# The third and fourth attention layers of a two-block perceiver written as one skewed pipeline over 32 tiles, with K and V of the third computed once for all heads and the rotation of the fourth done token by token

## The chip, the cores and the metric

One core of one Trainium2 chip runs the whole program. The metric is the device time of one execution in microseconds; the kernel before takes 1379.98 us (median of 3 runs, 1374.47 to 1382.54).

## What is computed

x has 64 sequences of 32 tokens of 256 floats. Six layers are added to it in turn, each on a layer norm of x: cross attention, sign attention, a mixture of 12 experts, then gather attention (here the **third layer**), rotary attention (the **fourth layer**), and a mixture of 8 experts. The change is about the third and fourth layers, cut here to what matters:

```python
def _L1_xattn_ref(q, kv, Wq, Wkv, Wc):              # third layer, kv: 257 rows of context a sequence
    qp = jnp.einsum('bld,ed->ble', q, Wq)
    scores = jnp.einsum('bld,bmd->blm', qp, kv)
    idx = jnp.argmax(scores, axis=-1)
    mem = jnp.take_along_axis(kv, idx[..., None], axis=1)
    mkv = jnp.einsum('bld,ed->ble', mem, Wkv)       # 16 numbers of K and 16 of V a token,
    mk, mv = jnp.split(mkv, 2, axis=-1)             # the same for all 16 heads
    logits = jnp.einsum('bhld,bmd->bhlm', qh, mk) * scale
    out = jnp.einsum('bhlm,bmd->bhld', softmax(logits), mv)
    return jnp.einsum('bld,ed->ble', out, Wc)

def _L1_attn_ref(x, Wq, Wk, Wv, Wo):                # fourth layer, causal, 16 heads of 16
    q, k = _rope(q), _rope(k)                       # pairs (x1, x2) -> (x1 cos - x2 sin, x1 sin + x2 cos)
    probs = softmax(where(causal, -inf, q k^T * attn_scale))
    return jnp.einsum('bse,he->bse', probs v, Wo)
```

## The kernel before

Tokens lie in 16 tiles of 128 (four sequences a tile). Every engine runs a program written out in order; semaphores (`s[...]`, counted per tile) tie the engines together. In each of the four attention layers, numbered k = 0 to 3, one **step** of `attention_step` does a different stage for each of several tiles. `tiles_of(k, st)` names them: normalised next `tf`, in the third layer looked up `tc`, projected `ta`, scored `tb`, weighed with V `tv`, projected out `to`. `attention_pair` runs layers k and k + 1 after one another and lets a few of their steps alternate.

The third layer (k = 2): TensorE transposes the normalised tile (XN into XT), multiplies by Wq, and scores the queries against 257 context rows (CXT, a 1028 KB transfer a tile). VectorE finds the best row (`look_up`), GpSimd gathers it (MEM), TensorE transposes it into CT and multiplies by Wk and Wv, whose 16 columns the host has repeated 16 times, so that K and V come out 256 wide. ScalarE copies K (QK) and V (VS). VectorE spreads K over the heads (`spread_k`: two multiplications with a mask, 128x1024 each, into KB), so that one product with KB gives the scores of every head. Softmax is two VectorE passes and an exponential on ScalarE. V goes to DRAM (v_rows) and comes back in four pieces (VB). PR holds probabilities, PT their transpose, OS and OT the heads' output and its transpose; Wo gives the layer's output, which VectorE adds to X.

The fourth layer (k = 3): Wq, Wk and both with swapped columns (Wqs, Wks) give four 128x256 products with the channel on the partitions. VectorE multiplies them by cosine and sine (`rotate`, RT), GpSimd adds the two (QK), VectorE spreads K over the heads, and TensorE scores. All of this lies in one step. The step also prepares the router of the following experts (XNA, Wr, `stats_all`).

What sets the order on TensorE in the fourth layer, and the wait in it that follows K:

```python
order = (score, transpose_out, transpose_router, transpose_x, transpose_probs, project_qk, project_out, route_logits,
         project_v, weigh_v)
def score():
    if live(tb, mid):
        wait(pe, "kb", k, tb + 1)
```

After the last experts, `final_step` mixes two expert rows a token (GY), projects them by Wf and stores the tile. SyncE issues there, tile by tile, the store of `out` and then the load of GY four tiles on.

## Time and profile before

| | |
|---|---|
| median of 3 runs | 1379.98 us |
| the profiled execution | 1370.75 us, of which span 1369.0 us |
| TensorE busy | 1167.6 us (85%) |
| VectorE busy | 651.5 us (48%) |
| ScalarE busy | 384.8 us (28%) |
| GpSimd busy | 295.4 us (22%) |
| mean granted clock | 0.94 of full speed |

The span is the time from the first instruction to the last, on the one core. A share over the whole program mixes six layers with different limits, so the rows further down are read stage by stage. PE is TensorE, PEld its weight loads, DVE is VectorE, ACT ScalarE, POOL GpSimd, SPq the queue of transfers that SyncE issues.

### The profile page before, as it was taken

What the parts mean: (1) busy time and instruction counts of PE and PEld (TensorE: products, weight loads), DVE (VectorE), ACT (ScalarE), POOL (GpSimd) and SP (SyncE); (2) the same over time, 40 slices, a digit from 0 to 9 for tenths busy, and PEclk for the clock granted to TensorE, in tenths of its full rate; (3) what the DMA queues carried; (4) which work ended last, traced back from release to release, by engine and by line L of the source; (5) the groups of instructions that cost most, each with busy time, mean ns of one, the idle gap of its engine ahead of it and who ended that gap; (6) DMA issues with size and microseconds to landing.
All of it is one profiled execution on the core that took longest, in us unless ns stands there. A gap on an engine that the chain in (4) does not pass through costs nothing.

```text
span 1369.0 us, 28927 instructions
## 1 busy us (share of the span) xinstructions
PE 1167.6 (85%) x10760; PEld 970.5 (71%) x10760; DVE 651.5 (48%) x1621; ACT 384.8 (28%) x1026; POOL 295.4 (22%) x348
## 2 busy tenths in 40 slices
PE   4998669997999999999778898777878279999976
PEld 3776445657999999999646565565656269999974
DVE  3777753472222222222368886655555733233224
ACT  2444331122222222222123332111212124444421
POOL 2112431302222222222111111111111023333310
PEclk9999888998999999999889999998888679999999
DMA  4322332004350155202545551111011053414315
GB/s 164 79 63 55 95 87 91 23 10 164 106 177 32 36 196 163 105 32 82 180 176 199 170 176 38 26 29 32 26 34 32 12 182 101 147 51 130 118 59 154
DMA packets 88899, 131.15 MB, mean 96 GB/s; under 512 B 44992, under 2 KB 72640, under 8 KB 83904
## 3 DMA queue, kind: packets, MB, share of 16 engines
q1 hardware_dynamic: 77248, 101.00, 23.8%
q0 software_dynamic: 8640, 23.60, 5.0%
q10 hardware_dynamic: 2880, 4.75, 1.0%
q8 instruction: 87, 1.43, 0.4%
q14 instruction: 44, 0.36, 0.1%
HBM read 103.37 MB, written 25.95 MB: 94 GB/s over the span
## 4 chain that ended last, share of the span: by engine, by line
PE 68%; DVE 14%; DMA 7%; issue 5%; ACT 3%; POOL 2%; SPq 1%; ACTq 0%; DVEq 0%; POOLq 0%
PE bank L1493 27%; PE bank L1502 13%; PE bank L1222 9%; DVE KB L893 6%; PE bank L1215 5%; DMA MEM<-in_ctx_rows,row 3%; PE bank L1229 2%; PE bank L1415 2%; PE bank L1430 2%; PE bank L1421 2%; PE bank L1247 2%; PE bank L1361 2%; POOL QK L534 1%; DMA GY<-y_rows 1%; DMA RT<-xn_rows,idx_from 1%
## 5 line engine op out<-in xcount | busy, mean ns | idle before, releaser
L1493 PE MATMUL bank<-XT,W 128*128 128x128 f32 x3312 | 387.2, 277 | 0.0
L1493 PEld LDWEIGHTS bank<-XT,W 128*128 128x128 f32 x3312 | 380.6, 194 | 0.1
L1158 DVE SCALAR_TENSOR_TENSOR HB<-bank,W,GS 128x128 f32<-128x128 f32 x414 | 126.2, 347 | 281.2 <-PE bank L1493 281.2
L1502 PE MATMUL bank<-W,HB 128*128 128x256 f32 x828 | 192.0, 379 | 0.0
L694 ACT ACTIVATE GS<-bank,W 128x128 f32<-128x128 f32 x414 | 129.2, 363 | 195.6 <-PE bank L1493 195.6
L555 POOL DMA_INDIRECT y_rows<-YS,idx_to x82 | 83.1, 1013 | 400.9 <-DVE YS L1166 396.9
L1502 PEld LDWEIGHTS bank<-W,HB 128*128 128x128 f32 x828 | 151.2, 190 | 17.2
L604 ACT COPY XT<-bank 128x256 f32<-128x256 f32 x146 | 54.5, 373 | 279.3 <-PE bank L1215 279.1
L893 DVE TENSOR_TENSOR KB<-QK,cst 128x1024 f32<-128x1024 f32 (+1 forms) x96 | 96.2, 1043 | 50.5 <-POOL QK L534 28.7
L547 POOL DMA_INDIRECT RT<-xn_rows,idx_from x82 | 79.7, 972 | 109.5 <-DVE idx_from L1065 80.9
L1166 DVE TENSOR_TENSOR YS<-bank,b 128x256 f32<-128x256 f32 x82 | 34.8, 425 | 141.5 <-PE bank L1502 141.5
L498 POOL TENSOR_TENSOR rstd<-var,minus_half 128x1 f32<-128x1 f32 x64 | 41.2, 644 | 271.2 <-DVE var L766 271.2
L1215 PE MATMUL bank<-cst,XN 128*128 128x128 f32 x160 | 37.7, 323 | 39.3 <-DVE XN L1181 17.8
L1361 PE MATMUL bank<-VB,PT 128*32 128x68 f32 x2048 | 45.9, 232 | 23.6 <-ACT PT L604 10.6
L1361 PEld LDWEIGHTS bank<-VB,PT 128*32 128x32 f32 x2048 | 34.9, 112 | 40.7 <-issue 27.0
L604 ACT COPY OT<-bank 128x256 f32<-128x256 f32 x48 | 17.9, 372 | 154.8 <-PE bank L1215 154.8
L1215 PEld LDWEIGHTS bank<-cst,XN 128*128 128x128 f32 x160 | 21.3, 161 | 50.0 <-DVE XN L1181 23.7
L1247 PE MATMUL bank<-KB,QK 128*32 128x256 f32 x512 | 47.8, 471 | 5.0 <-DVE KB L893 4.2
L770 DVE TENSOR_SCALAR XN<-X,mv,rstd 128x256 f32<-128x256 f32 x64 | 38.3, 599 | 24.8 <-POOL rstd L498 24.8
L502 POOL TENSOR_TENSOR rstd_all<-var_all,minus_half 128x1 f32<-128x1 f32 x32 | 18.4, 576 | 141.4 <-DVE var_all L781 141.2
L1245 PE MATMUL bank<-causal_bf,ident_bf 128*128 128x512 bf16 x16 | 7.5, 467 | 46.9 <-DVE KB L893 46.9
L1215 PE MATMUL bank<-cst,RT 128*128 128x128 f32 x164 | 32.5, 281 | 16.5 <-DMA RT<-xn_rows,idx_from 16.5
(180 smaller groups left out, 1594.3 us busy)
## 6 DMA issues: line engine op xcount, KB each, us to landing
W<-in_W SPq DMA_DIRECT2D x12, 1542.0 KB, 6.7
CXT<-in_ctxT SPq DMA_DIRECT2D x16, 1028.0 KB, 5.6
W<-in_W SPq DMA_DIRECT2D x9, 1028.0 KB, 5.0
W<-in_W SPq DMA_DIRECT2D x12, 768.0 KB, 6.4
v_rows<-VS SPq DMA_DIRECT2D x64, 136.0 KB, 1.7
VB<-v_rows SPq DMA_DIRECT2D x256, 34.0 KB, 2.0
GY<-y_rows SPq DMA_DIRECT2D x32, 256.0 KB, 2.9
W<-in_W SPq DMA_DIRECT2D x9, 512.0 KB, 4.9
```

Source lines behind the costliest of these rows:

```text
L547: nc.gpsimd.indirect_dma_start(out=XS[:, t % XR, :], out_offset=None, in_=xn_rows[m], in_offset=bass.IndirectOffsetOnAxis(ap=idx_from[:, t ...
L555: nc.gpsimd.indirect_dma_start(out=y_rows[m], out_offset=bass.IndirectOffsetOnAxis(ap=idx_to[:, tile:tile + 1], axis=0), in_=YS[:, t % 2, ...
L604: return nc.scalar.copy(out_, in_)
L694: last = nc.scalar.activation(GS[:, par, i, :], bank[1 + par][:, i * P:(i + 1) * P], ACT.Gelu if m == 0 else ACT.Identity, bias=bias)
L893: nc.vector.tensor_tensor(KB[:, u, c, 0:n, :], src.unsqueeze(1).to_broadcast([P, n, P]), m_.unsqueeze(2).to_broadcast([P, n, P]), ALU.mult ...
L1158: last = nc.vector.scalar_tensor_tensor(out=HB[:, u, 2 * r + i, :], in0=bank[3 + par][:, i * P:(i + 1) * P], scalar=bias, in1=GS[:, par, i ...
L1215: last = nc.tensor.transpose(dst[:, c * P:(c + 1) * P], src[:, c * P:(c + 1) * P], ident)
L1222: last = mm(dst[:, j * P:(j + 1) * P], w[:, c, j * P:(j + 1) * P], src[:, c, :], start=(c == 0), stop=(c == C2 - 1))
L1247: last = mm(bank[4][32 * b:32 * b + 32, c * HC * T:(c + 1) * HC * T], QK[:, u, c, 32 * b:32 * b + 32], KB[:, u, c, :, 32 * b:32 * b + 32], ...
L1361: last = mm(bank[6][32 * b:32 * b + 32, g * 4 * VE:(g + 1) * 4 * VE], PT[:, u, g, 32 * b:32 * b + 32], VB[:, u, b, :, g * VE:(g + 1) * VE] ...
L1493: last = mm(bank[bk][:, i * P:(i + 1) * P], W1[:, u, col:col + P], XT[:, u, c, :], start=(c == 0), stop=(c == 1))
L1502: last = mm(dst, HB[:, 1 - u, j, :], W2[:, 1 - u, j * D:(j + 1) * D], start=(j == 0), stop=(j == 2 * R - 1))
```

## The change

The third and fourth layers leave `attention_step` and get step functions of their own on every engine, `gather_layer(st)` and `rotary_layer(st)`, where `st - n` is the tile of a stage that runs n steps behind the first. `late_pair` runs them through one count of steps, the fourth layer 16 behind the third.

- Skew. In the third layer the look-up (`st - 1`), gathered row (`st - 2`), score (`st - 3`), softmax (`st - 4`), weighing (`st - 5`) and output (`st - 7`) lie in different steps; in the fourth the projection, the rotation (`st - 1`), its transposes (`st - 2`) and the scores (`st - 3`).
- Third layer. Wk is 128 wide and Wv 16; V is broadcast by ScalarE's copy. K is spread by one 128x512 multiplication; scores are 16 products of 64 rows in two row halves (`bank34`), as in the first two layers.
- Fourth layer. q and k are one product with the tokens on the partitions, 512 wide (Wqk3). VectorE rotates in three multiplications, GpSimd adds, TensorE transposes the four blocks, ScalarE copies them, VectorE spreads K in two multiplications of 128x512. Wqs3 and Wks3 are gone.
- V goes through a ring of 8 buffers in DRAM. The router runs one or more steps later.
- Last stage: SyncE issues the load four tiles on before it waits for the tile to be stored.

```diff
+        QRING = QK[:].rearrange("p a c n -> p (a c n)").rearrange("p (r c n) -> p r c n", r=4, c=C2)
+        QR = KB[:, :, 0, HC // 2:HC, :].rearrange("p a h n -> p a (h n)")
...
+        wcols = {"Wk2": P, "Wv2": HD, "Wqk3": 2 * D}
...
+        def late_pair(third, fourth):
+            for st in range(-2, NT + 10 + NT):
+                if st < NT + 8:
+                    third(st)
+                if st >= NT - 2:
+                    fourth(st - NT)
...
+            def gather_layer(st):
+                if live(st + 4):
+                    load_results(0, st + 4)
+                if live(st - 4):
+                    spread_v(2, st - 4)
+                if live(st - 2):
+                    store_v(2, st - 2)
+                if live(st + 2):
+                    done(sp, "cs_ps", 2, st)
+                    sp.dma_start(CXT[:, st % 2, :, :, :], a["ctxT"][:, one(st + 2), :, :, :]).then_inc(s["cxt"][st % 2], 16)
+            def rotary_layer(st):
+                if live(st - 4):
+                    spread_v(3, st - 4)
+                if live(st - 9):
+                    store_row(1, st - 9)
+                if live(st - 1):
+                    store_v(3, st - 1)
...
-            for t in range(NT):
-                sp.wait_ge(fin["out"], t + 1)
-                sp.dma_start(out[:, one(t), :], X[:, one(t), :]).then_inc(fin["dma"], 16)
+            for t in range(NT + 2):
                 if t + 4 < NT:
                     load_results(1, t + 4)
+                if t >= 2:
+                    sp.wait_ge(fin["out"], t - 1)
+                    sp.dma_start(out[:, one(t - 2), :], X[:, one(t - 2), :]).then_inc(fin["dma"], 16)
             sp.wait_ge(fin["dma"], 16 * NT)
...
+            def gather_layer(st):
+                if live(st - 1):
+                    done(pool, "row", 2, st - 1)
+                    done(pool, "mt_ps", 2, st - 3)
                     nc.gpsimd.indirect_dma_start(
-                        out=MEM[:, 1 - u, :], out_offset=None, in_=a["ctx_rows"],
...
+                        in_offset=bass.IndirectOffsetOnAxis(ap=row[:, (st - 1) % 2:(st - 1) % 2 + 1], axis=0)
+                        ).then_inc(s["mem"][(st - 1) % 2], 16)
+                if live(st + 2):
+                    root("var", "rstd", s, n_before("var", 2), st + 2, st % 2)
+            def rotary_layer(st):
+                if live(st - 1):
+                    done(pool, "rope", 3, st - 1)
+                    done(pool, "qt_ps", 3, st - 3)
+                    nc.gpsimd.tensor_tensor(QR[:, (st - 1) % 2, :], RT[:, 0, :], RT[:, 1, :], ALU.add).then_inc(s["qk_sb"], 1)
...
+                if live(st - 2):
+                    done(act, "kv_ps", 2, st - 2)
+                    done(act, "kb", 2, st - 4)
+                    move(KT[:, st % 2, :], bank[6][:, DV:DV + P]).then_inc(s["k_sb"], 1)
+                    done_dma(act, "vd", 2, st - 4)
+                    move(VS[:, st % 2, :, :, 0:HD], bank[6][:, DV + P:DV + P + HD].unsqueeze(1).unsqueeze(1).to_broadcast([P, 4, 4, HD])
+                         ).then_inc(s["v_sb"], 1)
...
+            def mask_k(k, t, src, c):
+                done(dve, "sc_ps", k, t - 2)
+                nc.vector.tensor_tensor(KB[:, t % 2, c, 0:HC // 2, :], src.unsqueeze(1).to_broadcast([P, HC // 2, P]),
+                                        const("quad_mask").unsqueeze(2).to_broadcast([P, HC // 2, P]), ALU.mult).then_inc(s["kb1" if c else "kb"], 1)
...
+            def rotary_layer(st):
+                if live(st - 1):
+                    done(dve, "qk_ps", 3, st - 1)
+                    done(dve, "qk_sb", 3, st - 2)
+                    q = bank[1][:].rearrange("p (g d) -> p g d", d=HD)
+                    nc.vector.tensor_tensor(RT[:, 0, :].rearrange("p (g d) -> p g d", d=HD), q,
+                                            const("cos").unsqueeze(1).to_broadcast([P, 2 * H, HD]), ALU.mult)
+                    pairs = bank[1][:].rearrange("p (g i j) -> p g i j", i=HD // 2, j=2)
+                    turned = RT[:, 1, :].rearrange("p (g i j) -> p g i j", i=HD // 2, j=2)
+                    for j in range(2):
+                        last = nc.vector.tensor_tensor(
+                            turned[:, :, :, j], pairs[:, :, :, 1 - j],
+                            const("sin")[:, j * HD // 2:(j + 1) * HD // 2].unsqueeze(1).to_broadcast([P, 2 * H, HD // 2]), ALU.mult)
+                    last.then_inc(s["rope"], 1)
+                if live(st - 4):
+                    softmax(3, st - 4)
+                if live(st + 1):
+                    done(dve, "xt_ps", 3, st - 1)
+                    norm_apply(s, n_before("stat", 3), st + 1, (st + 1) % 2)
+                if live(st - 6):
+                    heads_out(3, st - 6)
+                if live(st - 2):
+                    done(dve, "qt_sb", 3, st - 2)
+                    mask_k(3, st - 2, QK[:, st % 2, 2, :], 0)
+                    mask_k(3, st - 2, QK[:, st % 2, 3, :], 1)
+                if live(st - 7):
+                    residual_late(3, st - 7)
+                if live(st + 2):
+                    done(dve, "res", 2, st + 2)
+                    norm_stats(s, n_before("stat", 3), st + 2, st % 2)
+                if live(st - 8):
+                    router_stats(1, st - 8)
+                if live(st - 9):
+                    router_norm(1, st - 9)
...
+            def score_late(k, t):
+                done(pe, "kb", k, t)
+                if k == 3:
+                    done(pe, "kb1", 3, t)
+                done(pe, "sub", k, t - 1)
+                u = t % 4 if k == 2 else t % 2
...
+                if live(st - 5):
+                    done(pe, "v_sb", 2, min(st - 2, NT - 1))
+                    weigh_late(2, st - 5)
+                if live(st):
+                    done(pe, "q_sb", 2, st)
...
+                    transpose_probs_late(3, st - 5)
+                if live(st - 10):
+                    pe.wait_ge(ms[1]["xn"], st - 9)
+                    done(pe, "res", 3, min(st - 8, NT - 1))
+                    transpose_tile(bank[7][:, 0:2 * P], XNA[:, (st - 10) % 4, :]).then_inc(ms[1]["xt_ps"], 1)
+                if live(st):
+                    done(pe, "xt_sb", 3, st)
+                    done(pe, "rope", 3, st - 1)
+                    done(pe, "q_sb", 2, NT - 1)
+                    for c in range(C2):
+                        last = mm(bank[1][:], XT[:, st % 2, c, :], W["Wqk3"][:, c, :], start=(c == 0), stop=(c == C2 - 1))
+                    last.then_inc(s["qk_ps"], 1)
+                if live(st - 2):
+                    done(pe, "qk_sb", 3, st - 2)
+                    done(pe, "pt_sb", 3, min(st - 5, NT - 1))
+                    for i in range(4):
...
+                    project_rows(bank[2][:, D + E1 * (st - 10):D + E1 * (st - 9)], Wr[1], CT[:, 0, :, :], E1).then_inc(ms[1]["lg_ps"], 1)
+                if live(st - 1):
+                    done(pe, "v_sb", 3, st - 2)
+                    done(pe, "idx", 2, NT - 1)
+                    project_rows(bank[2][:, 0:D], W["Wv3"], XT[:, (st - 1) % 2, :, :]).then_inc(s["v_ps"], 1)
+                if live(st - 5):
+                    weigh_late(3, st - 5)
+                if live(st - 3):
+                    score_late(3, st - 3)
```

The first place is TensorE's row in a full step of the third layer. In `order`'s lines the names are tiles, and the line numbers are those of each file. Before:

```order
L1307 MATMUL bank<-cst,PR 128x128 x4
L1215 MATMUL bank<-cst,XN 128x128 x2
L1229 MATMUL bank<-Wo,OT 128x256 x2
L1222 MATMUL bank<-XT,Wq 128x128 x4
L1215 MATMUL bank<-cst,MEM 128x128 x2
L1361 MATMUL bank<-VB,PT 32x68 x16
L1222 MATMUL bank<-CT,Wk 128x128 x4
L1380 MATMUL bank<-CXT,QK 32x257 x8
L1229 MATMUL bank<-Wv,CT 128x256 x2
L1247 MATMUL bank<-KB,QK 32x256 x8
L1215 MATMUL bank<-cst,OS 128x128 x2
```

And with the change:

```order
L1388 MATMUL bank<-cst,OS 128x128 x2
L1388 MATMUL bank<-cst,XN 128x128 x2
L1510 MATMUL bank<-cst,PR 128x128 x4
L1388 MATMUL bank<-cst,MEM 128x128 x2
L1395 MATMUL bank<-XT,Wq 128x128 x4
L1402 MATMUL bank<-Wo,OT 128x256 x2
L1564 MATMUL bank<-CT,Wk 128x128 x2
L1402 MATMUL bank<-Wv,CT 128x16 x2
L1413 MATMUL bank<-KB,QK 32x128 x16
L1523 MATMUL bank<-VB,PT 32x68 x16
L1577 MATMUL bank<-CXT,QK 32x257 x8
```

The product with Wk is half as long and that with Wv 16 columns wide, the scores are twice as many of half the width, and the product with CXT stands last in the step.

The second place is VectorE's row in a full step of the fourth layer (RT is the rotated pair of products, KB the spread K). Before:

```order
L871 TENSOR_TENSOR RT<-bank,cst 128x512 x2
L790 TENSOR_SCALAR XNA<-X,mv_all,rstd_all 128x256
L849 TENSOR_TENSOR X<-X,bank 128x256
L777 BN_STATS stats_all<-X 128x6
L779 BN_AGGR mv_all<-stats_all 128x2
L781 TENSOR_SCALAR var_all<-mv_all 128x1
L893 TENSOR_TENSOR KB<-QK,cst 128x1024 x2
L907 RECIPROCAL rc<-bank 128x16
L909 TENSOR_TENSOR OS<-bank,rc 128x256
L819 TENSOR_REDUCE mx<-bank 128x16
L822 TENSOR_TENSOR PR<-bank,mx 128x512
```

And with the change:

```order
L1085 TENSOR_TENSOR RT<-bank,cst 128x512
L1090 TENSOR_TENSOR RT<-bank,cst 128x256 x2
L1029 TENSOR_REDUCE mx<-bank 128x16
L1032 TENSOR_TENSOR PR<-bank,mx 128x512
L887 TENSOR_SCALAR XN<-X,mv,rstd 128x256
L1039 RECIPROCAL rc<-bank 128x16
L1041 TENSOR_TENSOR OS<-bank,rc 128x256
L1051 TENSOR_TENSOR KB<-QK,cst 128x512 x2
L1046 TENSOR_TENSOR X<-X,bank 128x256
L879 BN_STATS stats<-X 128x6
L881 BN_AGGR mv<-stats 128x2
L883 TENSOR_SCALAR var<-mv 128x1
```

The rotation moved to the head of the step, ahead of the softmax, and the spreading of K is half as wide and waits behind XN and OS.

## Rows read from the trace of the kernel before

**Rows 1.** Windows: stretches of the span, with busy times, clock, transfers.

```profile
core 0: us, PE busy (x) PEld busy (x) DVE busy (x) ACT busy (x) POOL busy (x), PEclk, DMA share, GB/s
...
712.00:830.00 118.00, 105.72 (x1260) 70.69 (x1260) 94.77 (x211) 41.72 (x101) 18.63 (x24) 1.00 0.53 175
885.00:1057.00 172.00, 132.10 (x1247) 101.89 (x1246) 97.88 (x203) 29.27 (x71) 27.33 (x35) 0.86 0.12 30
902.60:916.68 14.08, 10.83 (x105) 8.22 (x103) 8.02 (x17) 2.44 (x7) 2.32 (x3) 0.88 0.12 30
1327.00:1369.00 42.00, 23.77 (x96) 16.53 (x96) 19.05 (x48) 5.96 (x16) 0.00 (x0) 0.88 0.49 150
```

**Rows 2.** Timeline, one step of the third layer: start, us, what.

```profile
765.85 1.11 PE L1222 MATMUL bank<-XT,Wq 128*128 128x128 f32 x8
...
767.72 0.44 PE L1215 MATMUL bank<-cst,MEM 128*128 128x128 f32 x2 [0.75 <-DMA MEM<-in_ctx_rows,row]
...
768.70 1.16 PE L1222 MATMUL bank<-CT,Wk 128*128 128x128 f32 x8
...
769.47 0.41 DVE L770 TENSOR_SCALAR XN<-X,mv,rstd 128x256 f32<-128x256 f32 x1
...
770.30 2.36 DVE L893 TENSOR_TENSOR KB<-QK,cst 128x1024 f32<-128x1024 f32 x2 [0.42 <-ACT QK L604]
...
770.79 1.13 PE L1229 MATMUL bank<-Wv,CT 128*128 128x256 f32 x4
...
771.85 0.64 PE L1247 MATMUL bank<-KB,QK 128*32 128x256 f32 x8
...
775.15 1.11 PE L1222 MATMUL bank<-XT,Wq 128*128 128x128 f32 x8
```

**Rows 3.** Timeline, one step of the fourth layer.

```profile
906.48 1.29 DVE L871 TENSOR_TENSOR RT<-bank,cst 128x512 f32<-128x512 f32 x2 [2.51 <-PE bank L1222]
...
907.14 0.51 PE L1229 MATMUL bank<-Wr,CT 128*128 128x8 f32 x4
...
909.88 1.26 POOL L534 TENSOR_TENSOR QK<-RT 128x512 f32<-128x512 f32 x1
...
911.17 2.36 DVE L893 TENSOR_TENSOR KB<-QK,cst 128x1024 f32<-128x1024 f32 x2 [1.89 <-POOL QK L534]
...
912.45 0.56 PE L1245 MATMUL bank<-causal_bf,ident_bf 128*128 128x512 bf16 x1 [3.23 <-DVE KB L893]
...
916.68 1.16 PE L1222 MATMUL bank<-XT,Wq 128*128 128x128 f32 x8
...
916.79 0.61 ACT L604 COPY PT<-bank 128x512 f32<-128x512 f32 x1
```

**Rows 4.** Timeline, a step of the first layer.

```profile
60.70 0.73 POOL L520 TENSOR_TENSOR X<-X,rows 128x256 f32<-128x256 f32 x1
60.77 0.81 DVE L770 TENSOR_SCALAR XN<-X,mv,rstd 128x256 f32<-128x256 f32 x1 [0.67 <-POOL rstd L498]
...
62.56 1.29 DVE L893 TENSOR_TENSOR KB<-QK,cst 128x512 f32<-128x512 f32 x2
...
63.92 0.67 PE L1240 MATMUL bank<-KB,QK 64*32 64x128 f32 x32
```

**Rows 5.** Timeline, products of 512 columns before the first experts.

```profile
242.84 1.88 PE L1415 MATMUL bank<-CXT,first_w 128*128 128x512 f32 x4
```

**Rows 6.** Timeline: first transposes of the third layer, start of the last routing.

```profile
682.53 0.66 PE L1215 MATMUL bank<-cst,XN 128*128 128x128 f32 x2 [8.84 <-issue]
...
692.88 0.44 PE L1215 MATMUL bank<-cst,MEM 128*128 128x128 f32 x2 [3.13 <-DMA MEM<-in_ctx_rows,row]
...
1072.37 0.29 DVE L962 TENSOR_TENSOR LG<-bank,br 128x128 f32<-128x128 f32 x1 [1.66 <-PE bank L1229]
```

**Rows 7.** Tile GY, last stage: ns min/median/max, starts; idle time.

```profile
L1178 DVE TENSOR_SCALAR XN<-GY,wts x16: 346/354/355, 1330.2 to 1363.3; 128x256 f32<-128x256 f32 x16
...
  DMA GY<-y_rows: 18.4, 14
```

More of the change, by code:

```diff
@@ L43 @@
 TAU = 1.5
+VR = 8
 def constants():
@@ new lines, in weigh_late @@
+            def weigh_late(k, t):
+                done(pe, "pt_sb", k, t)
+                done_dma(pe, "vb", k, t)
+                done(pe, "o_sb", k, t - 1)
+                for g in range(4):
+                    for b in range(BT):
+                        last = mm(bank[6][32 * b:32 * b + 32, g * 4 * VE:(g + 1) * 4 * VE], PT[:, t % 2, g, 32 * b:32 * b + 32],
+                                  VB[:, t % 2, b, :, g * VE:(g + 1) * VE], start=True, stop=True, skip_group_check=True)
+                last.then_inc(s["o_ps"], 1)
```

457 lines of the change are left out of this document (268 added, 189 removed).

## The prediction

> **What bounds the kernel now.** I read the busy times by stage first, then one steady step of each layer in order of time, then the last stage. Three numbers matter in each: the distance between two steps, what TensorE and VectorE do in one, and which wait is in it.
>
> In the third layer a step takes 9.30 us: the product with Wq starts at 765.85 and again at 775.15 [rows 2]. Over 118 us, 12.7 such steps, TensorE is busy 105.72 and VectorE 94.77 [rows 1], 8.3 and 7.5 us a step, at full clock. Neither fills the step, since one chain goes round in it: look-up, gathered row (TensorE waits 0.75 for it), the product with Wk, ScalarE's copy of K (VectorE waits 0.42 for it), the spreading of K over 2.36 us, and then the next look-up [rows 2].
>
> In the fourth layer the step from 902.60 takes 14.08 us, with 10.83 of TensorE and 8.02 of VectorE in it [rows 1]. VectorE waits 2.51 for the four products, rotates (1.29), and waits 1.89 for GpSimd's sum, which takes 1.26 and starts late behind a router's root; the spreading takes 2.36, and TensorE stands for 3.23 before it can score [rows 3]. The layer is a chain, and no engine is full. The granted clock of its long stretch is 0.86, in the third layer 1.00 [rows 1].
>
> In the last stage sixteen tiles start between 1330.2 and 1363.3, 2.2 us apart, and 18.4 us of VectorE's idle time end with the load of GY [rows 7]. Transfers have a share of 0.49 at 150 GB/s [rows 1].
>
> **The third layer with the change.** The product with Wk halves: 1.16 becomes 0.58. That with Wv falls from 1.13 [rows 2] to something like the 128x8 product of 0.51 [rows 3]: 0.62 off. The scores are twice 0.64 now [rows 2]; in the first layer, in the form that they get, 0.67 [rows 4]: 0.61 off. TensorE has 8.3 - 0.58 - 0.62 - 0.61 = 6.5 us a step. VectorE has 7.5 - 2.36 + 0.65 (half of the 1.29 for two multiplications of 512, [rows 4]) = 5.8. The ring through the gathered row is cut: the look-up is first in VectorE's step, and its row is used two steps on.
>
> What remains of waits is inside TensorE's step. The product with Wo now waits for ScalarE's copy of the gathered row, the fourth in a row of copies, and the weighing for ScalarE's copies of K and V, two after one product. One copy of 256 columns takes about two thirds of the 0.61 of one of 512 [rows 3], so 0.4 us; the second wait exceeds the scores that cover it by about 0.4, the first is about 0.2, and I leave 0.2 for hand-overs: 7.3 us a step. Bounds: 6.5 (nothing waits) and 9.3 (the ring is not cut). I am near the lower one, since both engines have their work and little else.
>
> **The fourth layer with the change.** TensorE loses four products of about 1.1 [rows 2, 3] for one of 512 columns (1.88, [rows 5]) and four transposes, twice the 0.44 of two [rows 2] at most. It ends near 7 us at full clock and is not the bound. VectorE: 8.02 - 2.36 + 1.29 for the spreading [rows 1, 3, 4], less 1.29 for the old rotation, plus the new one. That is 0.65 for cosine and two strided multiplications of 256 columns, which no row shows: between 0.32 each (half of 512) and 0.65 each (stride costs double); I take 0.42, the nearest row being XN's 0.41 for 256 [rows 2]. So 1.5, and 7.2 us in all; small gaps between dependent passes add 0.3.
>
> One chain is left in the step. TensorE has one bank for q and k, so its next product waits for the rotation, which is VectorE's first piece. From there product (1.88), four transposes (0.6 to 0.9) and a copy of 512 (0.61, [rows 3]) make about 3.2 us until VectorE can spread K. Meanwhile it has softmax, XN and the heads' output, by the order about 2.4. It waits 0.8: 7.2 + 0.3 + 0.8 = 8.3, and I take 8.5, between 7.2 (all covered) and 11 (the strided passes at double cost, 0.5, and the chain uncovered, 2). GpSimd's sum of 1.26 is not used until the next step and hides. TensorE's longest wait shrinks from 3.23 to little over 1, so the clock should stay at its upper level. What is queued behind the waiting product on TensorE is everything but the first transposes, and its end (the scores) is needed by the softmax only one step later.
>
> **Moves that cost nothing.** SyncE stores a router row at the end of VectorE's step and V's store and four loads stand behind it; the ring of 8 gives V three steps, where store and load need under one. If that cover were gone, TensorE would wait a step's rest at the weighing. Weights for two products fewer are loaded during the experts.
>
> **The whole.** The first product starts at 682.53 in both. Step 2 needs the first gathered row, 692.88 as before [rows 6]; its chain is the same. Steps 2 to 6 grow as stages join: 4.5, 4.5, 5, 6, 6, to about 718.5. Steps 7 to 15: 9 x 7.3 = 66, to 784. Steps 16 to 23 drain the one layer and fill the other; adding both layers' pieces gives 6 to 7 us of either engine, I take 7.6 with waits: 61, to 845. Eight full steps of the fourth: 68, to 913. Ten draining steps, a whole layer deep: 6.5, 6, 5, 4.5, 3.5, 3, 2.7, 2, 1.5, 1.8 = 36.5, to 949.5. Routing starts there and not at 1072.37 [rows 6]: **123 us off**. That is 2.0 x 16 in the third, some 5.6 x 16 in the fourth, and nothing from the longer drain, whose steps are short.
>
> Last stage: the load is issued two tiles earlier than the store allows now, and gets four steps instead of two. What remains is VectorE's work, 19.05 / 16 = 1.2 us a tile [rows 1], or the transfers: 384 KB a tile at 150 / 0.49 = 306 GB/s takes 1.3. I take 1.6 for 2.2: 15 x 0.6 = **9 us off**; bounds 0 and 13.
>
> 1370.75 - 123 - 9 = 1238.8 against the profiled execution. The median of the runs is 0.7% above that execution, so 1247.
>
> **A rule against it.** XN took 0.81 us while a GpSimd pass of 0.73 ran that began 0.07 earlier [rows 4], and 0.41 in the third layer [rows 2]: the two seem to exclude each other. The new order puts the 1.26 us sum of GpSimd beside VectorE's softmax, and XN, and the spreading of K, not far behind. The Trainium skill ("SBUF — State Buffer", Who interferes with whom) says that VectorE's tensor_scalar in its fast mode, and its passes with two inputs in SBUF, share a port with GpSimd, and that whoever comes second is fully blocked. By that rule, the trace agrees. The softmax reads PSUM and should pass, and the sum should be over when XN comes (softmax 1.4 against 1.26). If it is not, each step of 24 loses up to 0.6.
>
> **Rivals.**
> - *The rotation's loop is longer.* 11 us a step, the upper bound above: (11 - 8.5) x 8, and half of that in the eight mixed steps: +30, 1277. For it: the strided passes have no row. Against: VectorE has other work to put in.
> - *The third layer stays at 9.3*, since transfers rise from 0.53 of the engines [rows 1] to 0.68 in a shorter step and a gathered row comes late: +18, 1265. Against: the row has a whole step.
> - *The port*: 24 x 0.6 = +14, 1261.
> - *The last stage gains nothing* (transfers queue): +9, 1256.
> - *Slower.* Look-up stands first in VectorE's step and waits for the last product of TensorE's, while TensorE's scores wait for K from the same VectorE step. If the two took turns, a step would be 6.5 + 5.8 = 12.3 and 7 + 7.5 = 14.5: +45, +48 and +48 for the three stretches and some 15 in the drain, 1403. It decides once every step is 5 us longer than I have it. Against: K is ready about 3.3 us into the step, and TensorE has 4 us of other work before the scores.
>
> **How the numbers follow.** Chances: my forecast 0.58, the rotation 0.14, the port 0.10, the third layer 0.08, the last stage 0.07, slower 0.03. The likeliest is 1247. Its own bounds: with every wait covered, 0.7 off each of 17 steps, 1 off eight, 6 off the drain and 4 off the last stage, 30 less: 1217. At the upper end two rivals together, 1290. No change that this kernel's measurement can tell is 0.5%, 7 us: only a mixture of rivals would land there (0.01).
>
> **What would show it.** The product with Wq 7.3 us apart in the third layer, with no wait for MEM; in the fourth the product of 512 columns 8.5 apart, released by the rotation, and a wait of under 1 us at the spreading of K; the clock near 1.00 in both; the last routing near 950; XN starts in the last stage 1.6 apart. Wrong would be: strided passes above 0.5 us, XN near 0.8, a wait for VB, or a step in which TensorE and VectorE are never busy together.

## The result, and the profile after

The changed kernel takes 1250.62 us in the median of 4 runs (1247.16 to 1252.19), beside 1377.62 of the kernel before on the same chip: a ratio of 0.907, with a 95% interval from 0.904 to 0.911. The forecast was 1247. The profiled execution took 1252.19, with a span of 1250.2.

Windows of the changed kernel, columns as in [rows 1]: steps 0 to 6 of the third layer, its steps 7 to 15, the eight steps that both layers share, the eight full steps of the fourth, the drain, and the last stage.

```profile
core 0: us, PE busy (x) PEld busy (x) DVE busy (x) ACT busy (x) POOL busy (x), PEclk, DMA share, GB/s
686.19:728.05 41.86, 32.50 (x433) 23.78 (x433) 28.86 (x83) 12.43 (x34) 10.64 (x14) 0.84 0.85 283
728.05:794.30 66.25, 57.49 (x994) 44.80 (x990) 50.87 (x140) 25.78 (x72) 13.91 (x18) 1.00 0.64 205
794.30:866.90 72.60, 60.87 (x722) 39.41 (x722) 45.62 (x112) 22.00 (x51) 13.95 (x15) 0.91 0.15 34
866.90:928.10 61.20, 57.35 (x776) 39.79 (x764) 52.30 (x138) 22.65 (x54) 18.82 (x23) 1.00 0.21 51
928.10:965.96 37.86, 29.78 (x420) 22.96 (x400) 24.19 (x67) 12.52 (x29) 7.23 (x10) 0.91 0.22 58
1224.00:1245.00 21.00, 18.43 (x84) 13.29 (x85) 16.37 (x44) 5.38 (x15) 0.00 (x0) 0.88 0.79 248
```

The two layers now take 279.8 us from the first transposes (686.19) to the routing (965.96), where they took 389.8 [rows 6]: **110 us less**. By the distance of the steps (9.30 and 7.42) about 30 of these lie in the third layer, an estimate, and the rest in the fourth and in the steps that both share. The routing starts 106.4 earlier, since this execution came to the third layer 3.7 later, in stages that the change doesn't touch. That is the spread of executions: in the thirteen traces with this part unchanged, this kernel's and the twelve below, the first look-up of the third layer starts between 686.8 and 691.9, and here at 691.9.

Timeline of one step of the third layer, to be laid beside [rows 2]:

```profile
743.03 0.43 DVE L1058 MAX8 top<-bank 128x8 f32<-128x257 f32 x1 [1.27 <-PE bank L1577]
...
746.64 0.42 DVE L1041 TENSOR_TENSOR OS<-bank,rc 128x256 f32<-128x256 f32 x1
...
747.17 0.68 PE L1564 MATMUL bank<-CT,Wk 128*128 128x128 f32 x4 [0.99 <-issue]
...
748.83 0.51 PEld L1523 LDWEIGHTS bank<-VB,PT 128*32 128x32 f32 x32 [0.30 <-ACT VS L669]
...
749.33 1.05 PE L1577 MATMUL bank<-CXT,QK 128*32 128x257 f32 x16
...
750.45 0.43 DVE L1058 MAX8 top<-bank 128x8 f32<-128x257 f32 x1 [1.28 <-PE bank L1577]
```

The step is 7.42 us (look-up at 743.03 and 750.45). The wait for the gathered row is gone, and so is that for ScalarE's copy of K. A new one stands ahead of Wk: 0.99 us, put down to "issue", which means that no record explains it. The code does: Wk writes bank 6, where the weighed heads lie, and waits until VectorE has made OS of tile st-6. That pass starts at 746.64 and takes 0.42; Wk starts 0.11 behind it, at 747.17. It is so in every full step. The Trainium skill ("PSUM — Partial Sum Buffer", PSUM bank collisions raise a hardware error) says that two engines may not access one bank on the same partitions at once, disjoint columns included, so that a kernel has to wait by banks; no run here shows what happens without the wait.

Timeline of one step of the fourth layer, beside [rows 3]:

```profile
875.05 0.74 DVE L1090 TENSOR_TENSOR RT<-bank,cst 128x256 f32<-128x256 f32 x2
...
875.87 1.27 POOL L597 TENSOR_TENSOR KB<-RT 128x512 f32<-128x512 f32 x1 [0.73 <-DVE RT L1090]
875.89 1.96 PE L1598 MATMUL bank<-Wqk,XT 128*128 128x512 f32 x4 [0.85 <-ACT XT L669]
...
877.03 0.40 DVE L887 TENSOR_SCALAR XN<-X,mv,rstd 128x256 f32<-128x256 f32 x1
...
877.68 0.60 PE L1604 MATMUL bank<-cst,KB 128*128 128x128 f32 x4
...
878.32 0.58 ACT L669 COPY QK<-bank 128x512 f32<-128x512 f32 x1 [2.54 <-PE bank L1604]
...
878.94 1.29 DVE L1051 TENSOR_TENSOR KB<-QK,cst 128x512 f32<-128x512 f32 x2 [0.88 <-ACT QK L669]
```

VectorE rotates (two strided passes from 875.05 on, 0.37 each, the last ended at 875.79), and the product starts 0.10 later, as it does in the other full steps. (The line puts its release down to the copy of XT, but that had ended at 875.01.) Then come four transposes and ScalarE's copy, and VectorE can spread K after a wait of 0.88. Five full steps from 875.89 on are 7.83 to 7.88 apart, with the one before them 7.53 and the one behind 7.18: 7.84 stands for the full step below, and the mean of the eight in the window is 7.65.

The last stage, tile XN (beside [rows 7]): 16 tiles between 1223.6 and 1244.5 are 1.39 us apart.

```profile
L1348 DVE TENSOR_SCALAR XN<-GY,wts x16: 344/348/353, 1223.6 to 1244.5; 128x256 f32<-128x256 f32 x16
...
  DMA GY<-y_rows: 6.3, 3
```

### The profile page after: what moved, and what is told of

Its sections match the earlier page's. It is cut to its first block, busy times and chain, and to the rows that moved or that the text cites. A ratio compares the mean times of both kernels' runs of the same rounds, so it can differ in the third digit from the quotient of the medians.

```text
span 1250.2 us, 29354 instructions
## 1 busy us (share of the span) xinstructions
PE 1090.7 (87%) x10840; PEld 913.5 (73%) x10840; DVE 601.5 (48%) x1621; ACT 386.8 (31%) x1042; POOL 298.4 (24%) x348
## 4 chain that ended last, share of the span: by engine, by line
PE 78%; DVE 7%; issue 5%; DMA 5%; ACT 3%; SPq 1%; ACTq 0%; POOL 0%; DVEq 0%; POOLq 0%
PE bank L1719 30%; PE bank L1728 14%; PE bank L1402 7%; PE bank L1388 5%; PE bank L1395 4%; PE bank L1598 3%; PE bank L1413 2%; PE bank L1641 2%; PE bank L1656 2%; PE bank L1647 2%; DVE KB L990 2%; PE bank L1523 2%; DMA MEM<-in_ctx_rows,row 1%; DMA RT<-xn_rows,idx_from 1%; DMA CT<-in_ctx 1%
## 5 line engine op out<-in xcount | busy, mean ns | idle before, releaser
L1413 PE MATMUL bank<-KB,QK 64*32 64x128 f32 x2048 | 45.5, 289 | 0.4 <-DVE KB L1051 0.4
L669 ACT COPY QK<-bank 128x256 f32<-128x256 f32 (+1 forms) x48 | 21.3, 443 | 75.0 <-PE bank L1604 36.4
L1482 PE MATMUL bank<-VB,PT 128*32 128x68 f32 x1024 | 23.9, 238 | 22.8 <-issue 12.0
L1598 PE MATMUL bank<-Wqk,XT 128*128 128x512 f32 x64 | 34.4, 664 | 9.5 <-issue 5.2
L1482 PEld LDWEIGHTS bank<-VB,PT 128*32 128x32 f32 x1024 | 18.3, 116 | 32.4 <-issue 18.4
L1388 PEld LDWEIGHTS bank<-cst,RT 128*128 128x128 f32 x164 | 23.1, 144 | 25.8 <-DMA RT<-xn_rows,idx_from 18.1
L1402 PE MATMUL bank<-Wo,OT 128*128 128x256 f32 x128 | 34.9, 395 | 5.9 <-ACT CT L669 4.4
```

The costliest lines, as they stand in the source:

```text
L669: return nc.scalar.copy(out_, in_)
L1388: last = nc.tensor.transpose(dst[:, c * P:(c + 1) * P], src[:, c * P:(c + 1) * P], ident)
L1402: last = mm(dst, src[:, c, :], w[:, c, 0:n], start=(c == 0), stop=(c == C2 - 1))
L1413: last = mm(bank34[32 * b:32 * b + 32, r, c * P:(c + 1) * P], q, KB[rows, u % 2, 0 if k == 2 else c, 0:HC // 2, 32 * b:32 * b + 32], start ...
L1598: last = mm(bank[1][:], XT[:, st % 2, c, :], W["Wqk3"][:, c, :], start=(c == 0), stop=(c == C2 - 1))
```

## The experiments

Each kernel is the changed one with one edit, except where said; the ratio is to the kernel before, measured on the same chip in the same rounds. "Against the change" is the difference of the ratios times 1377 us; the intervals of the two ratios together make that uncertain by some 6 us.

| kernel | median us | ratio and interval | against the change, us |
|---|---|---|---|
| the change | 1250.62 | 0.9072 (0.9035 to 0.9108) | |
| kv_bank2 | 1233.35 | 0.8981 (0.8954 to 0.9008) | -13 |
| pass_in | 1262.08 | 0.9164 (0.9140 to 0.9188) | +13 |
| pass_out | 1250.62 | 0.9079 (0.9051 to 0.9106) | +1 |
| l3_old_work | 1293.12 | 0.9384 (0.9349 to 0.9418) | +43 |
| kv2_old_work | 1256.21 | 0.9119 (0.9094 to 0.9144) | +6 |
| qr_first | 1243.98 | 0.9036 (0.9018 to 0.9053) | -5 |
| r_pass_in | 1252.66 | 0.9103 (0.9081 to 0.9125) | +4 |
| r_pass_out | 1249.27 | 0.9088 (0.9060 to 0.9116) | +2 |
| xn_early | 1249.81 | 0.9071 (0.9043 to 0.9099) | 0 |
| wo_first | 1247.47 | 0.9060 (0.9043 to 0.9077) | -2 |
| last_old | 1263.48 | 0.9175 (0.9158 to 0.9193) | +14 |
| best2 | 1226.65 | 0.8914 (0.8888 to 0.8940) | -22 |

Effects of a few us are therefore read from the steps in the traces, which agree within 0.01 to 0.1 us from one execution to the next at full clock.

### kv_bank2: K and V of the third layer out of bank 6

```
-    done(pe, "o_sb", 2, st - 6)
+    done(pe, "idx", 2, min(st - 1, NT - 1))
...
-        mm(bank[6][:, DV:DV + P], W["Wk2"][:, c, :], ...)
-    project_rows(bank[6][:, DV + P:DV + P + HD], W["Wv2"], ...)
+        mm(bank[2][:, 320:320 + P], W["Wk2"][:, c, :], ...)
+    project_rows(bank[2][:, 320 + P:320 + P + HD], W["Wv2"], ...)
```

> Edit against the changed kernel: in the third layer the products with Wk and Wv go to free columns of bank 2 (320 to 463) instead of bank 6, so that TensorE no longer waits there for the heads' output of tile st-6 but only for the look-up of the same step; the products with ctxT wait for ScalarE's copy of V in its place. Theory A (the step is one loop: look-up to heads' output on VectorE, 4.0 us, then Wk to the products with ctxT on TensorE, 3.2 us, 7.42 in all): the wait of 0.98 us ahead of Wk goes, the step falls from 7.42 to 6.5 to 6.7, which is TensorE's own work of 6.42, and the whole falls by 7 to 10 us to about 1242. Rival B (ScalarE's copies set the step): the wait comes back a little later, ahead of the weighing or the products with ctxT, the step stays at 7.3 to 7.4 and the time within 2 us.

Its timeline, one late step:

```profile
764.82 0.43 DVE L1059 MAX8 top<-bank 128x8 f32<-128x257 f32 x1
...
766.85 1.13 PE L1403 MATMUL bank<-Wo,OT 128*128 128x256 f32 x4
...
767.81 0.61 PE L1565 MATMUL bank<-CT,Wk 128*128 128x128 f32 x4
...
770.91 0.43 DVE L1059 MAX8 top<-bank 128x8 f32<-128x257 f32 x1 [0.98 <-PE bank L1578]
```

TensorE has no wait ahead of Wk. The edit takes a second guard of bank 6 away too, the weighing's wait for ScalarE's copy of V. By the starts, Wk now follows Wo by 0.96 instead of 2.12, and the weighing follows Wk by 1.49 instead of 1.66: the first guard was worth 1.16 a step, the second 0.17. The undisturbed step is 6.09 to 6.18 us, 1.3 shorter than before and shorter than expected; TensorE's pieces follow each other without a wait, and VectorE, in this step without the addition of a GY tile, waits 0.98 for them. Two of nine steps take 0.6 to 1.1 more, where the gathered row comes late again. Seventeen us by the medians and 13 by the ratios: the two profiled executions differ by 20 between the first transposes and the routing. Of these the nine full steps give 10 and the steps ahead of them 3. The other 7 lie behind the last look-up, where the clock stays at 1.00 here and does not in the changed kernel (more on that below); the two longest of the shared steps fell from 9.4 and 10.3 to 8.8 and 7.9. Theory A stands; ScalarE's copies don't set the step.

### pass_in and pass_out: the same pass in the loop and beside it

```
+    if 0 <= st <= 14:
+        nc.vector.tensor_tensor(RT[:, 0, :]..., const("ident")..., const("quad_mask")..., ALU.mult)
     if live(st - 6):
         heads_out(2, st - 6)
```

pass_out has these lines at the end of VectorE's step.

> Edit against the changed kernel: one more VectorE pass of 512 elements a row (0.68 us, of constants into a buffer that the third layer doesn't use) in each of the third layer's steps 0 to 14, placed ahead of the heads' output. Theory A (VectorE's stretch from the look-up to the heads' output is in the loop with TensorE's stretch from Wk on): the step grows by the whole pass, 7.42 to 8.1, 6 to 9 us in all, about 1258. Rival B (VectorE is not in the loop, since it is idle for 1.28 us a step): the pass is swallowed, 7.4 to 7.5 a step, under 2 us.

> Edit against the changed kernel: the same additional VectorE pass of 0.68 us in the same steps, placed at the end of VectorE's step, behind the statistics. Theory A: it stands where VectorE waits 1.28 us for the products with ctxT, outside the loop, so the step stays at 7.42 and the time within 2 us. Rival B (the step is set by VectorE's whole work): as much as the pass ahead of the heads' output costs.

Timeline of pass_in:

```profile
745.01 0.43 DVE L1058 MAX8 top<-bank 128x8 f32<-128x257 f32 x1 [2.58 <-PE bank L1580]
...
748.34 0.69 DVE L1073 TENSOR_TENSOR RT<-cst 128x512 f32<-128x512 f32 x1
...
749.76 0.68 PE L1567 MATMUL bank<-CT,Wk 128*128 128x128 f32 x4 [1.44 <-issue]
...
753.04 0.43 DVE L1058 MAX8 top<-bank 128x8 f32<-128x257 f32 x1 [1.27 <-PE bank L1580]
```

The pass (748.34) makes OS late, OS makes Wk late (its wait is now 1.44), and the step is 8.02 where the clock is full, 0.60 more. In pass_out the step is 7.42 as before. So VectorE's stretch from the look-up to OS is in the loop, and its later stretch isn't. The 13 us are more than 9 steps of 0.60, since the longer wait of TensorE came with a lower clock: 0.89 granted from 730 to 795 in pass_in, and 1.00 in the changed kernel and in pass_out; every second step or so took 9.3.

### l3_old_work and kv2_old_work: the old work in the new order

```
-    for c in range(C2):
+    for c in (0, 1, 0, 1) if st < 14 else (0, 1):
         mm(bank[6][:, DV:DV + P], W["Wk2"][:, c, :], ...)
+    if st < 14:
+        project_rows(bank[6][:, DV + P:DV + P + HD], W["Wv2"], ...)
...
+    if k == 2 and t < 12:
+        scores(k, u, 0)        # and scores(k, u, 1): each twice
...
+    for i in range(2 if k == 2 and t < 12 else 0):
+        nc.vector.tensor_tensor(RT[:, i, :]..., src..., const("quad_mask")..., ALU.mult)
```

kv2_old_work does this to kv_bank2.

> Edit against the changed kernel: about the work that the third layer had before, in the new order. For its first twelve tiles the products with Wk and Wv and the scores are done twice (1.77 us more of TensorE a step), and two more passes of 0.68 follow the spreading of K on VectorE. Theory A (one loop through both engines): both add, 7.42 + 1.77 + 1.36 = 10.5 a step, more than the 9.30 of the kernel before, and 28 to 38 us in all; the gain of the third layer is then that of the work left out, and the new order by itself costs there. Rival B (the sums of each engine set the step, as forecast): TensorE's 8.2 and the 0.8 of waits, 9.0 a step, 13 to 19 us in all.

> Edits against the changed kernel: K and V of the third layer in bank 2, and in its first twelve tiles the work doubled as before (products with Wk and Wv and the scores twice, 1.77 us of TensorE a step; two more passes of 0.68 on VectorE). Theory A (the loop through the heads' output was what made the old work cost 12.6 a step): with the loop cut the step is TensorE's 6.1 + 1.77 = 7.9 to 8.2 at full clock, below the 9.30 of the kernel before, and the whole 1250 to 1262. The new order then has a gain of its own in this layer, about 1.2 us a step, which the bank takes away. Rival B (the old work closes another loop, such as look-up, softmax, spreading of K and scores): 9.5 or more a step, and over 1270.

A window (columns as in [rows 1]) and timeline of l3_old_work:

```profile
735.00:796.00 61.00, 50.72 (x754) 40.56 (x750) 35.39 (x90) 14.37 (x40) 7.72 (x10) 0.78 0.45 143
```

```profile
788.92 1.44 PE L1571 MATMUL bank<-CT,Wk 128*128 128x128 f32 x8 [2.20 <-issue]
```

A step took 11.4 to 13.1 us, more than the 9.30 of the kernel before: TensorE waits 2.20 for OS, and the clock is 0.78 on average, so that its pieces behind that wait take nearly twice as long (the weighing 1.13 for 0.68, the products with ctxT 1.94 for 1.05). The +43 us are more than theory A's 28 to 38. No full step of the doubled work ran at full clock here, so the 10.5 of the loop alone is not shown; what is shown is that the loop and the clock together make the step longer than the 9.30 of the old order.

Timeline of kv2_old_work:

```profile
767.32 0.43 DVE L1062 MAX8 top<-bank 128x8 f32<-128x257 f32 x1
...
774.80 0.43 DVE L1062 MAX8 top<-bank 128x8 f32<-128x257 f32 x1
...
782.28 0.43 DVE L1062 MAX8 top<-bank 128x8 f32<-128x257 f32 x1
```

With the loop cut, the same work takes 7.47 a step where nothing disturbs it; two of the seven steps from 726.39 to 782.28 take 10.15 and 8.36, and their mean is 7.98. The time fits theory A, but its 7.9 to 8.2 was reckoned for TensorE, and it is VectorE that fills the step. It has no idle time (6.18 in kv_bank2 with an addition of GY, and 1.28 for the two passes), and TensorE's repeated products have added 1.38 by the distance of their starts, where I had 1.77 by their durations. So in this layer the new order with about the old work would be worth 9.30 - 7.47 = 1.8 us a step (1.3 by the mean of the seven), the work left out another 1.3 to 1.4, and the shared bank takes 1.3 back. (About the old work: VectorE got 1.28 of the 1.71 that it had lost.)

### qr_first: the rotated rows transposed ahead of the product

```
+    (four transposes of QR, tile st - 2)
     (product with Wq and Wk, tile st)
-    (four transposes of QR, tile st - 2)
```

> Edit against the changed kernel: in the fourth layer TensorE transposes the rotated rows of tile st-2 ahead of the product with Wq and Wk of tile st, instead of behind it. Theory A (product, transposes and copy are the chain behind VectorE's wait of 0.88 us at the spreading of K): that wait goes, but TensorE's own work of 7.0 to 7.2 us a step is close behind, so the step falls from 7.53 to 7.84 only to about 7.3 to 7.5: 2 to 5 us off in all. Rival B (the wait was for something else, or the product, which now starts about 0.5 us later, makes the next rotation late): no change or up to 5 us slower.

Timeline of a full step:

```profile
879.85 0.63 PE L1597 MATMUL bank<-cst,KB 128*128 128x128 f32 x4 [0.66 <-ACT PT L669]
...
881.13 1.29 DVE L1051 TENSOR_TENSOR KB<-QK,cst 128x512 f32<-128x512 f32 x2 [0.24 <-ACT QK L669]
...
883.10 0.42 DVE L1046 TENSOR_TENSOR X<-X,bank 128x256 f32<-128x256 f32 x1 [0.67 <-PE bank L1402]
```

The wait at the spreading of K falls from 0.88 to 0.24, but the transposes now wait 0.66 for ScalarE's copy of PT, everything behind them is late, and VectorE waits 0.67 at the residual. The full step is 7.96 instead of 7.84: no gain, and the forecast of 7.3 to 7.5 was wrong. The gain of about 5 us comes from the shared steps, where the products had been 9.39, 10.27 and 7.92 apart and are now 6.65, 7.48 and 7.55. Two things change there at once, the order and the clock (1.00 where it fell in the changed kernel, see below), and no run takes them apart.

### r_pass_in and r_pass_out: the fourth layer's loop

```
+    if 1 <= st <= 15:
+        nc.vector.tensor_tensor(YS[:]..., const("ident")..., const("quad_mask")..., ALU.mult)
     if live(st - 7):
         residual_late(3, st - 7)
```

r_pass_out has these lines ahead of the wait for QK.

> Edit against the changed kernel: one more VectorE pass of 0.68 us in each of the fourth layer's steps 1 to 15, behind the spreading of K and ahead of the residual. Theory A (the full step of 7.84 is one loop: rotation, product, four transposes, copy, spreading of K, then residual, statistics and XNA up to the next rotation): the pass stands in the loop and adds its whole length to every step, 8.5 instead of 7.84, 15 times 0.68 = 10 us in all, more where the clock falls. Rival B (TensorE's own work of 7.2 us sets the step): less than 3 us.

> Edit against the changed kernel: the same additional pass in the same steps, ahead of the spreading of K, where VectorE waits 0.88 us (3 us in the steps that both layers share) for ScalarE's copy. Theory A (that wait is the other side of the loop): the pass is swallowed, the step stays at 7.84 and the time within 3 us. Rival B (VectorE's whole work sets the step): as much as the pass behind the spreading costs.

Timeline of r_pass_in, then the idle time ahead of KB in r_pass_out and in the changed kernel (tile KB, 866 to 925: us, times):

```profile
885.94 1.29 DVE L1051 TENSOR_TENSOR KB<-QK,cst 128x512 f32<-128x512 f32 x2 [0.88 <-ACT QK L669]
...
887.15 0.68 DVE L1106 TENSOR_TENSOR YS<-cst 128x512 f32<-128x512 f32 x1
```

```profile
  ACT QK L669: 2.3, 7
```

```profile
  ACT QK L669: 6.2, 7
```

In r_pass_in the wait of 0.88 is still there and the step is 8.44, 0.60 more. In r_pass_out the pass fills the wait (6.2 becomes 2.3; in a full step 0.88 becomes 0.28) and the step stays at 7.84. So the full step is the loop of theory A. These two runs say what sets the step now. No run does for this layer what kv2_old_work does for the third: how much of its gain comes from the skew, from the smaller work, and from the clock (0.86 before, 1.00 in its full steps) is not shown. The size was wrong: the shared steps swallow the pass, and nine steps of 0.60 make 5 us, which the whole (+4) is in line with; the times of the two kernels can't be told apart by their intervals, only the steps can.

### xn_early: XN in the middle of GpSimd's sum

```
     nc.vector.tensor_reduce(top, sc, AX.X, ALU.max)      # softmax, tile st - 4
+    norm_next()                                          # XN of tile st + 1
     nc.vector.tensor_tensor(PR..., sc, top..., ALU.subtract)
```

> Edit against the changed kernel: in the fourth layer XN stands between the softmax's two passes, so that it runs in the middle of GpSimd's sum of 1.26 us (it now starts near that sum's end). Theory A (the two exclude each other on SBUF, as XN at 0.81 in the first layer lets one think; the Trainium skill, SBUF — State Buffer, Who interferes with whom, says that the second comer is fully blocked): XN takes 0.9 to 1.2 us instead of 0.41. VectorE waits 0.88 for QK later in the step, which covers most of it, so the whole changes by under 6 us. Rival B (they share): XN takes 0.41 to 0.5, and the sum perhaps longer.

Its timeline:

```profile
880.23 1.26 POOL L597 TENSOR_TENSOR KB<-RT 128x512 f32<-128x512 f32 x1 [0.94 <-DVE RT L1092]
...
880.67 0.98 DVE L887 TENSOR_SCALAR XN<-X,mv,rstd 128x256 f32<-128x256 f32 x1
...
883.30 1.29 DVE L1053 TENSOR_TENSOR KB<-QK,cst 128x512 f32<-128x512 f32 x2 [0.43 <-ACT QK L669]
```

XN took 0.98 in all eleven steps in which it stood between the two passes, for 0.40 in the changed kernel, where it starts 0.11 before the sum's end. It ended 0.16 behind the sum. The maximum of the softmax, which reads PSUM, kept its 0.68 beside the same sum. In qr_first two spreadings of K in the shared steps ran beside that sum and took 1.65 and 1.90 for 1.29. VectorE waited 0.43 instead of 0.88 for QK, and the step stayed at 7.84. Theory A, with its price covered here.

### wo_first: Wo ahead of the router's transposes in the drain

```
+    early = live(st - 7) and st >= NT + 1
+    if early:
+        project_out_late(3, st - 7)
+    (transposes of XNA, tile st - 10, to bank[1] instead of bank[7])
```

> Edit against the changed kernel: in the draining steps from the fourth layer's step 17 on, the product with Wo stands ahead of the router's two transposes, and these go to bank 1, which is free by then. Theory A (the drain is a loop: residual, statistics, GpSimd's root, XNA, two transposes, ScalarE's copy, Wo, residual, 3.7 to 3.9 us a step): the nine last steps fall to 2.0 to 2.8 us, the router's first pass starts 8 to 13 us earlier than at 965.96, and the whole is about 1240. Rival B (the drain is as deep as its chain of router root and XNA, with Wo in its shadow): under 3 us off.

Timeline of one of its steps:

```profile
950.74 1.10 PE L1402 MATMUL bank<-Wo,OT 128*128 128x256 f32 x4 [0.55 <-ACT OT L669]
...
952.52 0.61 PE L1402 MATMUL bank<-Wr,CT 128*128 128x8 f32 x4 [0.46 <-ACT CT L669]
...
953.96 1.10 PE L1402 MATMUL bank<-Wo,OT 128*128 128x256 f32 x4 [0.55 <-ACT OT L669]
```

About 2 us by the ratios, and 1.2 by the traces from the Wo of step 16 to the router's first pass: rival B, though not for B's reason. The distances of Wo are still 4.8 to 4.9 at first and 3.2 to 3.9 at the end. TensorE runs in its own order, and there are two round trips to ScalarE in it, now ahead of Wr (0.46) and ahead of Wo (0.55), with the transposes, Wo, Wr and the weighing between. By this reading one chain went and the other was nearly as long; no run tests it further.

### last_old: SyncE's old order in the last stage

```
-    if t + 4 < NT:
-        load_results(1, t + 4)
     if t >= 2:
         sp.wait_ge(fin["out"], t - 1)
         sp.dma_start(out[:, one(t - 2), :], ...)
+        if t + 2 < NT:
+            load_results(1, t + 2)
```

> Edit against the changed kernel: SyncE's last loop back in its old order, the store of tile t (which waits for its residual) ahead of the load of tile t+4. Theory A (the load behind the store's wait sets 2.2 us a tile, as in the kernel before; it was 1.39 with the new order): XN starts 2.1 to 2.2 us apart again, 11 to 13 us more, about 1263. Rival B (part of the 0.8 us comes from something else, such as less traffic or the clock): 1.6 to 1.9 a tile, 3 to 8 us more.

Tile XN in its last stage:

```profile
L1348 DVE TENSOR_SCALAR XN<-GY,wts x16: 346/353/354, 1222.6 to 1255.7; 128x256 f32<-128x256 f32 x16
...
  DMA GY<-y_rows: 18.3, 14
```

The tiles are 2.2 us apart again, VectorE again waits 18.3 us for GY in 14 pieces (18.4 in 14 in [rows 7]), and the whole takes 14 us more, 13 by the medians. The order of those two lines is all of the gain of the last stage.

### best2: what the experiments point to

kv_bank2, wo_first, and the transposes of QR ahead of the product up to the fourth layer's step 6 only.

> Edit against the changed kernel: K and V of the third layer in bank 2; Wo ahead of the router's transposes (with bank 1 for these) in the drain; the rotated rows transposed ahead of the product only up to the fourth layer's step 6, where both layers' steps stand together, since that order took 7.96 a step instead of 7.84 in the full steps. Theory A (the three gains are in different places): 17 and 3 us as measured apart, and 3 to 5 of the 7 of the third, since the move of K and V had itself made two of the steps concerned shorter (7.92 and 8.75 for 10.3 and 9.4): 23 to 26 us, about 1226. Rival B (they are the same idle time): no better than 1233.

The median is 1226.65, 24 us below the changed kernel and 22 by the ratios. The parts lie in different places: third-layer steps of 6.1 (three of nine take 0.1 to 1.3 more), shared steps of 6.66, 7.48 and 7.54, full ones of 7.84. Against kv_bank2 alone the gain is 9 us by the ratios, uncertain by 5, but only 2 between the two profiled executions from first transposes to routing; what the second and third edit add to the first is the least certain part.

## Why the prediction was right, point by point

**The total was right within 4 us, and by errors that cancel.** Stage by stage, forecast and measured (the third-layer start taken out): steps 0 to 6, 36.0 and 41.9; steps 7 to 15, 65.5 and 66.2; the shared steps, 61 and 72.6; the full steps of the fourth layer, 68 and 61.2; the drain, 36.5 and 37.9. Together 267 and 280. So 12.8 us too little, to which this execution's late start adds 3.7; the stages behind the routing take 3.1 off. Against the profiled execution (1252.19) the sum of 1238.8 was 13 low. The other part of the cancelling is the factor of 1.007 from execution to median, 8 us: it was an accident of the execution before, and this one lies 0.1% above its median.

**The third layer, 7.3: the number right, the reason wrong.** I had TensorE's work at 6.5 and 0.8 of waits, at the weighing for V and at Wo. The wait at the weighing hides nearly whole behind other work (only the weight load waits, 0.30, worth 0.17 of the step by kv_bank2), and at Wo there is none here. The 0.99 is at Wk, for a bank. I had read the waits of the products for their data and not for their target: the line that waits for o_sb stands in the diff. That TensorE has 6.5 was too high as well: by the distance of starts it is 6.1, as kv_bank2 shows, since successive entries overlap by some 0.1.

**The look-up's ring is cut**, as forecast: no wait for MEM in the full steps.

**The fourth layer, 8.5: measured 7.84.** The wait at the spreading of K was forecast at 0.8 and is 0.88, and it is released by the chain that I named. Over-sized was VectorE's work: the two strided passes take 0.74 together, 0.37 each, where I took 0.42 and feared 0.65, and its 51.4 us of work in 60 are 6.7 a step, not 7.2. The chain that decides is also longer than I said: the wait closes a loop with the work behind it, so that VectorE's work behind the spreading counts in full and that ahead of it not at all (r_pass_in, r_pass_out).

**The shared steps are the term that was mis-sized**: 7.6 forecast ("adding both layers' pieces gives 6 to 7 us of either engine, I take 7.6 with waits"), 9.1 measured. Timeline of the changed kernel there:

```profile
826.09 1.11 PE L1523 MATMUL bank<-VB,PT 128*32 128x68 f32 x32 [1.99 <-DVE OS L1041]
...
828.28 3.78 PE L1598 MATMUL bank<-Wqk,XT 128*128 128x512 f32 x4 [0.46 <-ACT XT L669]
...
833.57 1.29 DVE L1051 TENSOR_TENSOR KB<-QK,cst 128x512 f32<-128x512 f32 x2 [5.71 <-ACT QK L669]
```

VectorE waits 5.71 for QK. Product, transposes and copy stand behind the other layer's pieces in TensorE's order, the weighing among them, and the weighing itself waits 1.99 for OS. And the product took 3.78 instead of 1.95: TensorE was at its lower level (1.2 GHz; the granted clock is 0.50 from 828 to 832), after that idle time. kv_bank2 has the same step at full clock, with the product at 805.78:

```profile
808.83 1.29 DVE L1052 TENSOR_TENSOR KB<-QK,cst 128x512 f32<-128x512 f32 x2 [2.83 <-ACT QK L670]
```

There the wait is 2.83, and from the product's start to the spreading it is 3.05 instead of 5.29. So about half of the 5.71 came with the lower clock, and half stands at full clock too. From the last look-up to the ninth product it is 66.5 us there and 73.7 here: of the 11.6 that this stretch was off, 7.2 go with the clock and the bank, which that one edit moves together. qr_first, which keeps 1.00 too, wins its 5 us here. What makes the clock fall in one kernel and not in another with the same 1.99 of idle time (kv_bank2 has it as well) stays open.

**The first steps** took 5.9 more. Timeline of TensorE:

```profile
702.98 0.44 PE L1388 MATMUL bank<-cst,MEM 128*128 128x128 f32 x2 [1.71 <-DMA MEM<-in_ctx_rows,row]
...
709.98 0.59 PE L1388 MATMUL bank<-cst,MEM 128*128 128x128 f32 x2 [2.89 <-DMA MEM<-in_ctx_rows,row]
```

The gathered row is late (in the step before these two by 0.42, and in a later one by 1.21), 6.2 us in four steps. I had let these steps grow with the engines' work alone; the transfers have a share of 0.85 of the queues' time at 283 GB/s there, and a gathered row lands 5.8 us after its issue (median), for 4.9 in the steps behind and 3.0 in the kernel before. The granted clock is 0.84 besides. That the transfers' load makes the row late is argued; no run tests it.

**The drain** is 1.4 off in sum, with another shape: steps of 3.7 where I had 3 to 1.5, since the early ones were short. Its loop, from the changed kernel:

```profile
953.26 1.13 PE L1402 MATMUL bank<-Wo,OT 128*128 128x256 f32 x4 [0.46 <-ACT CT L669]
...
955.55 0.41 DVE L907 TENSOR_SCALAR XNA<-X,mv_all,rstd_all 128x256 f32<-128x256 f32 x1
...
956.50 0.37 ACT L669 COPY CT<-bank 128x256 f32<-128x256 f32 x1 [1.08 <-PE bank L1388]
...
956.92 1.13 PE L1402 MATMUL bank<-Wo,OT 128*128 128x256 f32 x4 [0.46 <-ACT CT L669]
```

Residual, statistics, XNA, transposes, ScalarE's copy and Wo follow each other, and Wo starts 3.66 after Wo.

**The last stage**: 9 off forecast, with bounds of 0 and 13; measured 12 to 14. The tiles come 1.39 apart and not 1.6; I kept 0.3 for a wait that isn't there.

**The rivals.** The rotation's loop existed and cost nothing near 11. The third layer did not stay at 9.3; l3_old_work shows that it would have been above it with the old work. The port decided nothing, for the reason given: the sum is nearly over when XN starts. xn_early shows the price that was named, 0.57 for the 0.6, where it isn't over. The Trainium skill ("SBUF — State Buffer", Who interferes with whom) says that the second comer is fully blocked; by that rule, the trace agrees, with a pass from PSUM going on beside it. That the last stage gains nothing is refuted by last_old. The slower case, in which both engines take turns, had a small share of truth: the third layer's loop is such a turn, over half of each engine's work.

## What to carry to other kernels

Where products share a PSUM bank with something else, the bank's last reader is a wait like any other: list for every product what it reads *and* what it writes into, before the step is summed. In a step with two engines that wait for each other, find the loop, and count the work inside it at full length and the work beside it at nothing; one dummy pass in each place shows on which side it lies. When two stages overlap in one instruction stream, their steps need not add like work: here the second layer's product stood behind the first layer's weighing, which waited for VectorE, and part of the price came through the clock.

## What was not expected of the hardware

A VectorE pass of 0.68 us put into a chain of passes made the step 0.60 longer (pass_in and r_pass_in both), and TensorE's repeated products added 1.38 where their durations say 1.77: entries that follow each other overlap in the profile. The Trainium skill ("Perfetto Trace Analysis", Optimizing Scalar/DVE Operations) says that a profiled duration of VectorE holds a write acknowledgement which overlaps the next instruction; the trace agrees in kind, with 0.08 of 0.68. TensorE's idle time can cost a second time, through the clock: in l3_old_work a wait of 2.20 came with a mean clock of 0.78, and steps that come to 10.1 at full clock (an estimate: 7.42 + 1.38 + 1.28) took 11.4 to 13.1. It need not: kv_bank2 had the same wait of 1.99 as the changed kernel and kept 1.00.
